# Splitting each 128-column score product of a scan kernel into four 32-column products on TensorE

## The chip, the cores and the metric

The kernel runs on one core of a Trainium2 chip. The metric is the device time of one execution in microseconds (us); lower is better. The time is a median over runs; the profile is one further execution, whose own time is given beside its span.

## The reference

One layer: a layer norm of `x` (4 sequences, 4096 tokens, 512 features), then the sum of `x`, a state-space mixer and a small feed-forward part. The mixer is what matters here. Per head (32 heads of 32 channels, 64 states) it computes a recurrence over tokens:

```
def step(h, inp):
    a_t, gb_t, c_t, x_t = inp
    h = a_t[:, :, None, None] * h + x_t[..., None] * gb_t[:, :, None, :]
    y = jnp.einsum('bhpn,bhn->bhp', h, c_t) + D[None, :, None] * x_t
```

`gb` (B) and `c` (C) are rotated by angles that depend on the token. Everything is float32.

## The kernel before

The recurrence is computed in chunks of T = 128 tokens. One iteration of the outer loop takes one chunk of each of the NB = 4 sequences (512 tokens); there are 32 iterations. In an iteration the 32 heads are handled in NG = 8 groups of HG = 4 heads, and each group in two halves i = 0 and 1 of two sequences each. The running number of a half is n = 2g + i + 1, so there are 16 halves an iteration and 512 in all. The order of work on each engine is written out by hand, with semaphores between engines.

For a half, TensorE does among other things:

- `products(it, n)` (L1092 on): the scores, for two sequences b, two head pairs q and two heads j of a pair: B (64 states x 128 source tokens, the stationary operand) against C (64 states x 128 tokens, moving). Head j uses rows 64 j to 64 j + 63 of the array, and its result goes to the PSUM bank `cbank[j]`. Eight matmuls, float32, recorded on L1108.
- `outputs(it, n)`: the masked scores against the inputs (eight matmuls of 128 rows x 32 columns of the array, L1128), then the carried state against C (eight matmuls of 64 rows x 32 columns, L1136; head h takes row half h mod 2 and column quarter h).
- between them `to_heads` (L1151) and `rotate` (L1177) of neighbouring groups, the transposes of `turn_x` (L1143), the input projections `project` (twelve float16 matmuls of 512 moving columns, L1080) and, once a group, four matmuls of the features (L1228).

A float32 matmul shows in the trace as two passes (two LDWEIGHTS and two MATMUL records); a float16 one and a transpose show as one. In the main loop the order on TensorE is, for each group g: products(2g+1); to_heads; rotate, project, rotate; outputs(2g+1); products(2g+2); turn_x; rotate; project; rotate; outputs(2g+2); the four matmuls of L1228. So products(2g+2) comes straight behind the L1136 matmuls of outputs(2g+1), and products(2g+1) straight behind L1228 of the group before (for g = 0, behind a projection).

VectorE multiplies the scores with the decays (`scores`, L842, two operations for each half), after which `outputs` of that half may run. It also adds rotated heads (L815), combines outputs (L853, L855) and, in the groups near the end of an iteration, refines the next chunk's layer-norm factors (L786 to L793).

A `wait_ge` on TensorE that is followed by a matmul is carried by that matmul's weight load; when several stand in a row, the others are instructions of TensorE's sequencer.

Of the kernel before, what the change touches and what calls it, by code (L numbers as in the profile page):

```python
# [30 lines left out]
NB, T = 4, 128  # L31
# [80 lines left out]
def mixer(nc, u, w_in, w_out, w_ffn, pcols, bout, mh_bias, consts, out, n_iter):  # L112
    with ExitStack() as ctx:
# [9 lines left out]
        def sem(name):  # L123
            return ctx.enter_context(nc.semaphore(name))
# [3 lines left out]
        def count(name, events, unit=1):  # L128
            c = Count(sem(name), events, unit)
            counts.append(c)  # L130
            return c
# [39 lines left out]
        bh = arena[:, 8 * TOK:12 * TOK].rearrange("p (s q t) -> p s q t", s=2, q=2)  # L171
        ch = arena[:, 12 * TOK:16 * TOK].rearrange("p (s q t) -> p s q t", s=2, q=2)
# [32 lines left out]
        cbank, ybank = (cA, cB), (y0, y1)  # L205
# [51 lines left out]
        rot_mm, head_ok = count("rot_mm", 4 * NG), count("head_ok", 4 * NG)  # L257
        mask_ok, cb_mm, exp_ok, s_mul = count("mask_ok", 2 * NG), count("cb_mm", 2 * NG), count("exp_ok", 2 * NG), count("s_mul", 2 * NG)

        pool_step, dve_step, sp_step = sem("pool_step"), sem("dve_step"), sem("sp_step")  # L260
        y_mm, t1_ok, yc_ok = count("y_mm", 2 * NG), count("t1_ok", 2 * NG), count("yc_ok", 2 * NG)
        cum_out, ecum_out = count("cum_out", 1, 16), count("ecum_out", 1, 16)
        ld_in = [count(f"ld_in{k}", len(range(k, 2 * NG, LD_SLOTS)), 16) for k in range(LD_SLOTS)]
# [809 lines left out]
        def _(pe):  # L1073
            mm = nc.tensor.matmul
# [19 lines left out]
            def products(it, n):  # L1094

                g, i = (n - 1) // 2, (n - 1) % 2
                pe.wait_ge(s_mul.sem, s_mul.at(it, n - 1))
                if n == 1:
                    pe.wait_ge(gw_ok.sem, gw_ok.at(it, 1))
                if i == 0:  # L1100
                    pe.wait_ge(head_ok.sem, head_ok.at(it, 4 * g + 4))
                    pe.wait_ge(ft_ok.sem, ft_ok.at(it, 1))
                for b in range(2):
                    for q in range(2):
                        for j in range(2):
                            r = slice(DS * j, DS * j + DS)
                            tok = (2 * i + b) * T
                            m = mm(cbank[j][:, (2 * q + b) * T:(2 * q + b + 1) * T], bh[r, g % 2, q, tok:tok + T],  # L1108
                                   ch[r, g % 2, q, tok:tok + T], start=True, stop=True, skip_group_check=True)
                m.then_inc(cb_mm.sem, 1)  # L1110

            def outputs(it, n):
# [78 lines left out]
            def main(it, pre):  # L1191
                n = it + 1
                for g in range(NG):
                    products(it, 2 * g + 1)
                    if g:
                        to_heads(it, g - 1)
# [7 lines left out]
                    elif pre:  # L1204
                        turn_u(n, 0)
                    outputs(it, 2 * g + 1)
                    products(it, 2 * g + 2)
                    if g + 1 < NG:
                        turn_x(it, g + 1)
# [172 lines left out]
```

## Time and profile before

| | us |
|---|---|
| median of 3 runs | 4645.53 (4643.86 to 4654.0) |
| the profiled execution, its own time | 4642.94 |
| span of the profiled execution | 4641.1 |
| TensorE matmul busy | 4460.1 |
| VectorE busy | 3891.3 |
| mean granted TensorE clock | 0.996 of full speed |

The span is what lies between the first and the last instruction; 1.8 us of the execution's time lie outside it. Ends of matmul records are modelled, so the argument goes by the starts of TensorE's instructions and by how many started in a stretch.

### The profile page before, as it was taken

What the parts mean: (1) busy time and instruction counts of PE and PEld (TensorE: products, weight loads), DVE (VectorE), ACT (ScalarE), POOL (GpSimd) and SP (SyncE); (2) the same over time, 40 slices, a digit from 0 to 9 for tenths busy, and PEclk for the clock granted to TensorE, in tenths of its full rate; (3) what the DMA queues carried; (4) which work ended last, traced back from release to release, by engine and by line L of the source; (5) the groups of instructions that cost most, each with busy time, mean ns of one, the idle gap of its engine ahead of it and who ended that gap; (6) DMA issues with size and microseconds to landing.
All of it is one profiled execution on the core that took longest, in us unless ns stands there. A gap on an engine that the chain in (4) does not pass through costs nothing.

```text
span 4641.1 us, 122269 instructions
## 1 busy us (share of the span) xinstructions
PE 4460.1 (96%) x42688; PEld 2830.2 (61%) x42688; DVE 3891.3 (84%) x6715; ACT 3168.5 (68%) x7496; POOL 1965.6 (42%) x1676
## 2 busy tenths in 40 slices
PE   1999999999999999999999999999999999999999
PEld 0566666666666666666666666666666666666665
DVE  6788888888888888888888888888888888888886
ACT  3677667666776777676767676766767666767675
POOL 3444344433444444444444444434444334444344
PEclk9999999999999999999999999999999999999999
DMA  4233322333223333223333233332233332233321
GB/s 128 78 118 105 95 75 89 120 111 97 90 70 113 118 106 98 79 81 120 117 98 98 69 100 120 111 98 86 75 113 118 102 97 76 88 120 112 97 92 66
DMA packets 364020, 457.24 MB, mean 99 GB/s; under 512 B 15268, under 2 KB 277668, under 8 KB 362916
## 3 DMA queue, kind: packets, MB, share of 16 engines
q1 hardware_dynamic: 363622, 450.86, 30.6%
q8 instruction: 382, 6.26, 0.6%
q14 instruction: 16, 0.12, 0.0%
HBM read 413.05 MB, written 37.75 MB: 97 GB/s over the span
## 4 chain that ended last, share of the span: by engine, by line
PE 86%; DVE 8%; issue 4%; SPq 1%; DMA 0%; DVEq 0%; ACT 0%; POOL 0%; ACTq 0%
PE bank L1080 29%; PE bank L1108 11%; PE bank L1128 6%; PE bank L1136 6%; PE bank L1249 5%; PE bank L1242 5%; PE bank L1241 5%; PE bank L1228 5%; PE bank L1177 5%; PE bank L1143 3%; PE bank L1151 2%; DVE arena L815 1%; DVE ld L842 1%; DVE x_lo L805 1%; PE bank L1089 1%
## 5 line engine op out<-in xcount | busy, mean ns | idle before, releaser
L542 ACT ACTIVATE ld<-ld,gw 128x128 f32<-128x128 f32 x3072 | 935.7, 389 | 7.3 <-issue 4.1
L1080 PE MATMUL bank<-x_hi,w_hi 128*128 128x512 f16 x2304 | 878.0, 381 | 17.1 <-DVE x_lo L805 11.7
L1080 PE MATMUL bank<-x_lo,w_hi 128*128 128x512 f16 x2304 | 875.5, 380 | 0.0
L1080 PE MATMUL bank<-x_hi,w_lo 128*128 128x512 f16 x2304 | 875.4, 380 | 0.0
L484 POOL TENSOR_TENSOR state<-state,dec 128x256 f32<-128x256 f32 x256 | 162.1, 633 | 1378.9 <-PE bank L1136 1356.2
L842 DVE TENSOR_TENSOR ld<-bank,ld 128x512 f32<-128x512 f32 x768 | 492.3, 682 | 169.8 <-PE bank L1108 167.9
L1108 PE MATMUL bank<-arena 64*128 64x128 f32 x8192 | 595.5, 285 | 19.5 <-issue 19.3
L1108 PEld LDWEIGHTS bank<-arena 64*128 64x128 f32 x8192 | 498.0, 187 | 117.0 <-issue 84.7
L557 ACT ACTIVATE sig<-bank,scales 128x512 f32<-128x512 f32 x256 | 175.9, 687 | 533.2 <-PE bank L1080 533.2
L469 POOL TENSOR_SCALAR_AFFINE_SELECT ld<-ld 128x1024 f32<-128x1024 f32 x384 | 420.1, 1103 | 224.1 <-DMA ld<-cum_all 224.1
L491 POOL TENSOR_TENSOR res<-res,bout_bc 128x512 f32<-128x512 f32 x128 | 178.3, 1393 | 756.1 <-DMA res<-in_u_dram 756.1
L815 DVE SCALAR_TENSOR_TENSOR arena<-bank,scales,bshare 128x512 f32<-128x512 f32 x512 | 380.6, 743 | 112.2 <-PE bank L1177 111.9
L815 DVE SCALAR_TENSOR_TENSOR arena<-bank,scales,cshare 128x512 f32<-128x512 f32 x512 | 380.1, 742 | 88.1 <-PE bank L1177 88.1
L1241 PE MATMUL bank<-wo_hi,arena_r 128*128 128x512 f32 x1024 | 422.4, 413 | 0.7 <-ACT arena_r L574 0.7
L551 ACT ACTIVATE x_t<-bank,scales 128x512 f32<-128x512 f32 x256 | 175.7, 686 | 351.0 <-PE bank L1080 341.8
L1242 PE MATMUL bank<-wo_r,arena_r 128*128 128x512 f32 x1024 | 404.0, 395 | 0.0
L455 POOL TENSOR_SCALAR arena<-x_t,pc 128x512 f32<-128x512 f32 x256 | 401.1, 1567 | 0.0
L1080 PEld LDWEIGHTS bank<-x_hi,w_lo 128*128 128x128 f16 x2304 | 225.1, 98 | 275.0 <-issue 3.9
L1177 PE MATMUL bank<-trig_h,rot 98*128 98x512 f16 x1024 | 383.6, 385 | 6.1 <-DVE rot L1057 5.5
L1080 PEld LDWEIGHTS bank<-x_lo,w_hi 128*128 128x128 f16 x2304 | 226.6, 98 | 263.5 <-issue 3.6
L1080 PEld LDWEIGHTS bank<-x_hi,w_hi 128*128 128x128 f16 x2304 | 226.0, 98 | 251.1 <-issue 18.6
L458 POOL TENSOR_TENSOR arena<-arena,yc 128x512 f32<-128x512 f32 x256 | 327.6, 1280 | 89.0 <-DVE yc L855 68.1
(164 smaller groups left out, 8998.5 us busy)
## 6 DMA issues: line engine op xcount, KB each, us to landing
ld<-cum_all SPq DMA_DIRECT2D x384, 512.0 KB, 5.0
ecum<-ecum_all SPq DMA_DIRECT2D x256, 256.0 KB
arena<-cum_all SPq DMA_DIRECT2D x128, 512.0 KB, 4.5
xn<-in_u_dram SPq DMA_DIRECT2D x32, 1024.0 KB, 6.8
res<-in_u_dram SPq DMA_DIRECT2D x128, 256.0 KB, 3.2
out_dram<-res SPq DMA_DIRECT2D x128, 256.0 KB, 2.1
arena<-in_w_in_dram SPq DMA_DIRECT2D x4, 1216.0 KB, 9.0
wo<-in_w_out_dram SPq DMA_DIRECT2D x1, 2048.0 KB
```

The lines of the kernel that those rows point to most:

```text
L455: nc.gpsimd.tensor_scalar(y[:, g, :], x_t[:, g % 2, :], col("D", g), None, ALU.mult).then_inc(dx_ok.sem, 1)
L458: nc.gpsimd.tensor_tensor(y[:, g, :], y[:, g, :], yc[:, :], ALU.add).then_inc(ysum_ok.sem, 1)
L469: nc.gpsimd.affine_select(out=v, in_=v, compare_op=ALU.is_ge, fill=BARRED, base=0, pattern=[[0, 2 * HG], [1, T]], channel_multiplier=-1).t ...
L542: e = nc.scalar.activation(v, v, ACT.Exp, bias=gw[:, 2 * i + b, h:h + 1])
L815: nc.vector.scalar_tensor_tensor(out=dst[:, g % 2, q, :], in0=bank[:, :], scalar=bias_down, in1=base[:, :], op0=ALU.mult, op1=ALU.add).the ...
L842: m = nc.vector.tensor_tensor(v, cbank[j][:, :].rearrange("p (q t) -> p q t", q=2), v, ALU.mult)
L1080: m = mm(bank[:, :], w[:, k, c0:c0 + P], x[:, k, :], start=(k == 0 and i == 0), stop=(k == KD - 1 and i == 2))
L1108: m = mm(cbank[j][:, (2 * q + b) * T:(2 * q + b + 1) * T], bh[r, g % 2, q, tok:tok + T], ch[r, g % 2, q, tok:tok + T], start=True, stop=Tr ...
L1128: mm(ybank[i][rows, b * T:(b + 1) * T], xs[:, g % 2, 0, 2 * i + b, rows], decay(n)[:, h, b * T:(b + 1) * T], start=True, stop=True, skip_g ...
L1177: mm(head_bank(g, q, which)[:, :], rot[0:NR, which, 2 * pair:2 * pair + 2, :].rearrange("p j n -> p (j n)"), trig[0:NR, :], start=True, st ...
L1241: mm(bank[:, :], y_hi[k][:, tok:tok + T], wo_hi[:, k, :], start=(k == 0), stop=False)
L1242: mm(bank[:, :], y_hi[k][:, tok:tok + T], wo_r[:, k, :], start=False, stop=False)
```

## The change

Each of the eight score matmuls of a half becomes four, each with 32 of the 128 source tokens as its stationary operand, against the same 128 moving columns. The four results go to the four quarters of the partitions of the same bank, so that the values land where they did. A half now has 32 score matmuls in place of eight. Also, a semaphore increment of TensorE stands behind the waits of `products`; nothing waits for it.

```diff
-        pool_step, dve_step, sp_step = sem("pool_step"), sem("dve_step"), sem("sp_step")
+        pool_step, dve_step, sp_step, pe_step = sem("pool_step"), sem("dve_step"), sem("sp_step"), sem("pe_step")
...
                     pe.wait_ge(head_ok.sem, head_ok.at(it, 4 * g + 4))
                     pe.wait_ge(ft_ok.sem, ft_ok.at(it, 1))
+                pe.sem_inc(pe_step, 1)
                 for b in range(2):
                     for q in range(2):
                         for j in range(2):
                             r = slice(DS * j, DS * j + DS)
                             tok = (2 * i + b) * T
-                            m = mm(cbank[j][:, (2 * q + b) * T:(2 * q + b + 1) * T], bh[r, g % 2, q, tok:tok + T],
-                                   ch[r, g % 2, q, tok:tok + T], start=True, stop=True, skip_group_check=True)
+                            for part in range(0, T, T // 4):
+                                m = mm(cbank[j][part:part + T // 4, (2 * q + b) * T:(2 * q + b + 1) * T],
+                                       bh[r, g % 2, q, tok + part:tok + part + T // 4], ch[r, g % 2, q, tok:tok + T],
+                                       start=True, stop=True, skip_group_check=True)
                 m.then_inc(cb_mm.sem, 1)
```

## Rows read from the trace of the kernel before

**Rows 1.** The page: busy time of the engines, and the granted clock in 40 slices
```profile
PE 4460.1 (96%) x42688; PEld 2830.2 (61%) x42688; DVE 3891.3 (84%) x6715; ACT 3168.5 (68%) x7496; POOL 1965.6 (42%) x1676
...
PEclk9999999999999999999999999999999999999999
```

**Rows 2.** The chain that ended last, whole span: shares by line
```profile
by line: PE bank L1080 29.0%; PE bank L1108 11.4%; PE bank L1128 5.6%; PE bank L1136 5.5%; PE bank L1249 5.2%; PE bank L1242 5.1%; PE bank L1241 5.1%; PE bank L1228 5.0%; PE bank L1177 4.7%; issue 4.2%; PE bank L1143 2.7%; PE bank L1151 2.4
```

**Rows 3.** TensorE: groups by line and shape (rows*columns of array, busy, mean ns)
```profile
L1108 PE MATMUL bank<-arena 64*128 64x128 f32 x8192 | 595.5, 285 | 19.5 <-issue 19.3
L1136 PE MATMUL bank<-arena,state 64*32 64x128 f32 x8192 | 328.0, 275 | 0.0
L1128 PE MATMUL bank<-ld,arena 128*32 128x128 f32 x6144 | 247.4, 279 | 8.9 <-DVE ld L842 8.1 <-issue 0.8
```

**Rows 4.** What TensorE waited for, whole span: total, times, longest
```profile
PE bank L1128 <- DVE arena L842: 34.8, 31, 1.1
PE bank L1108 <- issue: 19.3, 20, 2.0
PE bank L1080 <- DVE x_lo L805: 11.7, 32, 1.7
PE bank L1128 <- DVE ld L842: 8.1, 32, 1.4
```

**Rows 5.** TensorE in order of time, around a products of an even half
```profile
2014.18 0.64 PE L1136 MATMUL bank<-arena,state 64*32 64x128 f32 x16
2014.75 1.16 PE L1108 MATMUL bank<-arena 64*128 64x128 f32 x16
2015.84 0.66 PE L1143 MATMUL bank<-cst,x_t 128*128 128x128 f32 x4
```

**Rows 6.** The same, around a products of an odd half
```profile
2018.93 0.38 PE L1080 MATMUL bank<-x_hi,w_lo 128*128 128x512 f16 x1
2019.14 0.38 PE L1177 MATMUL bank<-trig_h,rot 98*128 98x512 f16 x1
2019.45 0.65 PE L1128 MATMUL bank<-ld,arena 128*32 128x128 f32 x16
2020.03 0.64 PE L1136 MATMUL bank<-arena,state 64*32 64x128 f32 x16
2020.60 1.12 PE L1228 MATMUL bank<-arena,feat_t 128*97 128x128 f32 x8
2021.64 1.16 PE L1108 MATMUL bank<-arena 64*128 64x128 f32 x16
2022.74 0.66 PE L1151 MATMUL bank<-feat,mh 97*64 97x128 f32 x8
```

**Rows 7.** L1128, stretch cut off at 2019.50, 2019.62 and 2019.73 us
```profile
2019.45 0.32 PE L1128 MATMUL bank<-ld,arena 128*32 128x128 f32 x4
2019.45 0.43 PE L1128 MATMUL bank<-ld,arena 128*32 128x128 f32 x8
2019.45 0.54 PE L1128 MATMUL bank<-ld,arena 128*32 128x128 f32 x12
```

**Rows 8.** L1108, stretch cut off at 2021.80, 2021.88 and 2021.98 us
```profile
2021.64 0.38 PE L1108 MATMUL bank<-arena 64*128 64x128 f32 x2
2021.64 0.49 PE L1108 MATMUL bank<-arena 64*128 64x128 f32 x4
2021.64 0.60 PE L1108 MATMUL bank<-arena 64*128 64x128 f32 x6
```

**Rows 9.** Weight loads of L1128, cut off at 2019.505 us
```profile
2019.45 0.16 PEld L1128 LDWEIGHTS bank<-ld,arena 128*32 128x32 f32 x8 [0.43 <-issue]
```

**Rows 10.** Sequencer instructions before (L1102) and behind (L1199) an iteration's first products
```profile
L1102 PEldq EVENT_SEMAPHORE  x1: 51/51/51, 554.5 to 554.5; - x1
...
L1199 PEldq ALU_OP  x1: 32/32/32, 554.6 to 554.6; - x1
```

**Rows 11.** VectorE and the busy time of a steady group
```profile
2017.66 1.28 DVE L842 TENSOR_TENSOR ld<-bank,ld 128x512 f32<-128x512 f32 x2
...
2128.49:2141.34 12.85, 12.85 (x148) 7.80 (x152) 10.84 (x20) 8.88 (x24) 6.97 (x7) 1.00 0.32 108
```

**Rows 12.** The chain in order of time, where VectorE refines the norm (start, us, what)
```profile
2034.57 1.12 PE bank L1108 x16
...
2038.53 1.33 DVE nt L788
...
2045.54 0.69 DVE arena L842
...
2046.35 0.64 PE bank L1128 x16
```

## The prediction, made before the kernel was changed

> **What bounds the kernel now.** I read the page first: TensorE is busy 96% of the span, VectorE 84%, and the granted clock is at full speed (2.4 GHz) in every slice [rows 1]. The chain of waits agrees: its shares are nearly all TensorE lines, and the score matmuls, L1108, hold 11.4% of it [rows 2]. What TensorE waits for in the main loop is small: 34.8 us before L1128 for VectorE, 31 times, and a few us elsewhere [rows 4]. So nearly everything that is taken from a group of matmuls comes off the end.
>
> Then I read TensorE in order of time. Its groups touch without a wait: a half's products start at 2014.75 and the next group at 2015.84, 1.09 us; in the other kind of half it is 2021.64 to 2022.74 [rows 5, 6]. 512 calls at 1.09 are 558 us, 12.0% of 4641; the chain has 11.4%, 529 us, so 29 us, some 27 calls, lie off it.
>
> **Whether the array has room.** This decides what splitting can give. The form of L1108 is 64 rows by 128 columns: two tiles, which together are the whole array, so it isn't half idle [rows 3]. Cutting the same stretch off at growing ends shows how tiles run: L1128, with four tiles of 128x32, starts four passes, then four more every 0.11 us [rows 7]; L1108 starts two, then two more every 0.11 [rows 8]. So a tile takes a pass every 0.11 us whatever its width, and distinct tiles run beside each other. Before, a half has 8 products x 2 passes = 16 passes on 2 tiles: 8 rounds. After, it has 32 x 2 = 64 passes on 8 tiles: again 8 rounds. The streaming is worth nothing either way; what is left are the edges of the group.
>
> **Edges, step by step.**
>
> 1. First round. L1128 runs 4 rounds in 2019.45 to 2020.03, 0.58 us [rows 6], which is 4 x 0.11 and 0.14 for the edges (change of the array's form, first weights). L1108 runs 8 rounds in 1.09: 8 x 0.11 and 0.21. The 128-column loads make its edge longer. Next to the L1128 group, eight rounds are 0.58 + 4 x 0.11 = 1.02, and starting eight tiles in place of four spreads a round by some 0.02 more: 1.04. That saves about 0.055 a call, in all 512.
> 2. Form of the array. From an L1080 (128x128) to L1177 (98x128, the whole array too) starts are 0.21 apart, from that L1177 to L1128 (128x32) 0.31 [rows 6], 0.09 to 0.10 more; every change of form has it. The new products are 64x32, and so is L1136 [rows 3], which stands straight ahead of the products in every even half [rows 5]. There the change of form is gone, and with it the edge of 0.14 (weights are loaded during the last round of L1136): 1.04 - 0.14 = 0.90 in place of 1.09, 0.19 a call, in 256 calls. The trace has no pair of groups of the same small form, so this is bounded: nothing at the worst (the 0.20 between the last start of L1136 and the next group stays), 0.14 at the most. I take the 0.14, since between groups of one form (L1080 and L1177) the trace shows no gap at all.
>
> The Trainium skill, "TensorEngine Tiling (Array Packing)", Key Properties, says that changing the tiling mode, and not just the tile, drains the array. By that page the even halves lose their drain, as in the sum; without it, the sum would be 36 us smaller.
>
> 3. The number of instructions. Each call has 48 more passes, so 96 more records, on TensorE. At its start L1128 gets 8 loads and 4 matmuls off within 0.055 us [rows 7, 9]: under 5 ns a record. A round of eight tiles has 16 records, 0.075 us, under the 0.11 of a pass, so it is hidden beneath the streaming. With no cover (over 0.11 a round) it would decide; see the rivals. The sequencer has to bring a product every 0.88 / 32 = 27 ns. Where an iteration starts, eight products lie between its instruction at 554.5 and the next at 554.6 [rows 10], with rounding less than 0.2 us including 0.05 of the first itself, so at most 19 ns each. It keeps up, with not much proven to spare.
> 4. The semaphore increment. It makes the sequencer wait where before a weight load waited. In even halves its wait is the one that L1128 has had already, and 1.1 us of L1128 and L1136 cover it. In odd halves it lies under L1136 and L1228. At an iteration's first products, there is no cover, and the queued products wait behind it: one more sequencer instruction, about 0.1 us, 32 times: 3 us lost. Who waits for these is VectorE's L842 alone.
>
> **What lies on the path.** Step 1: 256 odd calls x 0.055 = 14 us. Steps 1 and 2 together: 256 even calls x 0.19 = 49 us. Sum 63. Off the path is the even call beside which VectorE refines the norm: there the chain runs over VectorE from 2035 to 2046 and L1128 comes 1.12 us after TensorE is free [rows 12]; this is the 34.8 us of 31 waits [rows 4], and about the 27 calls that the chain lacks. Less 32 x 0.19 = 6, less 3 for step 4: 54 us. In the other groups VectorE is next to be late. A steady group takes 12.85 us, of which it is busy 10.84 [rows 11]; the change takes off 0.25, and its L842 at 2017.66 is done at 2018.94, 0.51 ahead of L1128 at 2019.45 [rows 6, 11]. Even if nothing of VectorE's moved up, 0.19 is less than 0.51. So it doesn't bind.
>
> From the profiled execution, 4642.9 - 54 = 4589; the median of the runs stands 2.6 us above it, so I say 4590, 1.2% less. What a measurement of this kernel can tell from no change is about 0.2%, 9 us.
>
> **Rivals.**
>
> - As above: 4590, own range 4574 to 4606 (the edges are known to 0.01 us or 5 us in all, and a term of the path may be off by 10). Chance 0.60.
> - The array pays its edge even between groups of one form: 256 x 0.14 = 36 us come back, less those 32 calls: 4590 + 31 = 4621. For it: no small same-form pair is in the trace. Against it: the extra 0.09 shows exactly where forms change. Chance 0.12.
> - Nothing changes: edges depend on the group, not on form and column count, or a wait on VectorE takes the time: 4637 to 4654. The margin of 0.51 speaks against the latter. Chance 0.07.
> - Slower, the other side: fewer than eight tiles run at once. Nowhere does the trace have more than four at work: L1136 has eight tiles of that form but uses only four, and gains nothing on L1128, 0.57 against 0.58 [rows 6]. If the queue does not look past the passes that wait for a busy tile far enough to reach the fifth to eighth tile, or the sequencer brings a product less often than every 27 ns, then rounds of four mean 16 rounds: + 8 x 0.11 = 0.88 a call, less the 0.055 or 0.19 saved: 512 x 0.88 - 63 = +388, to about 5030. It decides from the point where a round of eight tiles takes over about 0.125 us (where 8 rounds eat the 54 us saved: 54 / 512 / 8 = 0.013 over 0.11). Chance 0.13.
> - In between: rounds stretched a little by the issue of 16 records or by the loads: 4655 to 4850. Chance 0.05. Faster than my range, since idle tiles start earlier than I count: under 4574, chance 0.03.
>
> The Trainium skill speaks against the change in "TensorE: Matmul & The Clock Gate", Part 1, which gives about 62 ns of sequencer time for each MATMUL where it decodes them in software. An estimate by that page: 32 products x 62 ns = 1.98 us a call in place of 1.09, and 512 calls of it are 456 us more, near the slower rival. This case's rows, at most 19 ns a product [rows 10], do not agree with it.
>
> **Range and chances.** The first three cases hold 0.79, from 4574 to 4654. Taking a little off the far end of "same" and with some of the in-between case, 4572 to 4652. Faster: 0.60 + 0.12 + 0.03 = 0.75; same 0.07; slower 0.18.
>
> **What would show it.** In the trace after, L1108 should be 64x32 with x32768 records each of loads and matmuls; its stretch, cut off at growing ends, should start eight passes every 0.11 us; from its first start to the next group 1.04 us in odd halves, and in even halves the start of L1108 should come about 0.11 us after the last start of L1136 in place of 0.20, with L1143 some 0.19 earlier after L1136 than now. L1108's share of the chain should fall from 11.4% to near 10.2%. VectorE's waits for L1108 should hardly grow. The prediction is wrong if rounds hold fewer than eight passes or last over 0.12 us, if the gap behind L1136 stays at 0.20, or if L1128 begins to wait for L842 in steady groups.

## The result, and the profile after

The change makes the kernel faster by 0.7%: 4616.06 us median of 6 runs against 4645.85, ratio 0.9932, 95% interval 0.9919 to 0.9946. That is about 30 us where 54 to 56 were forecast: the time lies in the stated range, 4572 to 4652, but outside the one that the forecast's main case gave for itself, 4574 to 4606, and the gain is just over half of what the sum gave. The time lies nearest to the second case (4621).

In the lists after, the products stand on L1110 (L1108 before), the L1128 matmuls on L1131, the carried-state matmuls on L1139 (L1136 before), the features on L1231 (L1228), the transposes on L1146 (L1143) and `to_heads` on L1154 (L1151).

The page, the products' groups by shape and the chain's shares, to be read beside [rows 1, 2, 3]:

```profile
span 4615.8 us, 171684 instructions
...
PE 4426.2 (96%) x67264; PEld 2804.4 (61%) x67264; DVE 3886.7 (84%) x6715; ACT 3168.7 (69%) x7496; POOL 1974.0 (43%) x1676
```
```profile
L1110 PE MATMUL bank<-arena 64*32 64x128 f32 x32768 | 640.9, 274 | 23.4 <-issue 23.1
```
```profile
by line: PE bank L1080 28.9%; PE bank L1110 11.0%; PE bank L1131 5.6%; PE bank L1139 5.2%; PE bank L1252 5.2%; PE bank L1245 5.1%; PE bank L1244 5.1%; PE bank L1231 5.1%; PE bank L1180 4.7%; issue 4.6%; PE bank L1146 2.7%; PE bank L1154 2.4
```

Four times as many matmul records, the form 64x32, TensorE still the bound. The products' share of the chain fell to 11.0% only, where 10.2% was expected.

TensorE in order of time, first an even half (beside [rows 5]):

```profile
2001.49 0.65 PE L1131 MATMUL bank<-ld,arena 128*32 128x128 f32 x16
2002.06 0.51 PE L1139 MATMUL bank<-arena,state 64*32 64x128 f32 x9
2002.31 0.29 PE L1110 MATMUL bank<-arena 64*32 64x128 f32 x1
2002.31 0.28 PE L1139 MATMUL bank<-arena,state 64*32 64x128 f32 x2
2002.33 0.29 PE L1110 MATMUL bank<-arena 64*32 64x128 f32 x1
2002.33 0.27 PE L1139 MATMUL bank<-arena,state 64*32 64x128 f32 x1
2002.33 0.31 PE L1110 MATMUL bank<-arena 64*32 64x128 f32 x2
2002.41 0.29 PE L1139 MATMUL bank<-arena,state 64*32 64x128 f32 x4
2002.44 1.21 PE L1110 MATMUL bank<-arena 64*32 64x128 f32 x60
2003.59 0.33 PE L1146 MATMUL bank<-cst,x_t 128*128 128x128 f32 x1
```

The gap of 0.20 us behind the carried-state matmuls is gone, and more than that: four products start while these still run. The trace doesn't name tiles; by the code, the carried-state matmuls leave four of the eight idle, and four products is what those can take. From the first carried-state matmul to the transposes it is 1.53 us, against 1.66 [rows 5]. Taken to the nanosecond from the starts, the median of all 256 such stretches (224 end at the transposes, the others at a projection or at other outputs) is 1.523 against 1.663: 0.140 saved of the 0.19 expected.

Then an odd half (beside [rows 6]), and the same products cut off at growing ends, from 2009.45 to 2010.30 (beside [rows 7, 8]). The second number of a line runs to a modelled end, so steps between these lines are near those between starts only where the passes' modelled lengths are equal:

```profile
2008.35 1.11 PE L1231 MATMUL bank<-arena,feat_t 128*97 128x128 f32 x8
2009.39 1.16 PE L1110 MATMUL bank<-arena 64*32 64x128 f32 x64
2010.48 0.33 PE L1154 MATMUL bank<-feat,mh 97*64 97x128 f32 x2
```
```profile
2009.39 0.34 PE L1110 MATMUL bank<-arena 64*32 64x128 f32 x8
2009.39 0.45 PE L1110 MATMUL bank<-arena 64*32 64x128 f32 x16
2009.39 0.56 PE L1110 MATMUL bank<-arena 64*32 64x128 f32 x24
2009.39 0.67 PE L1110 MATMUL bank<-arena 64*32 64x128 f32 x32
2009.39 0.83 PE L1110 MATMUL bank<-arena 64*32 64x128 f32 x40
2009.39 0.94 PE L1110 MATMUL bank<-arena 64*32 64x128 f32 x48
2009.39 1.05 PE L1110 MATMUL bank<-arena 64*32 64x128 f32 x56
2009.39 1.16 PE L1110 MATMUL bank<-arena 64*32 64x128 f32 x64
```

Here nothing is gained to speak of: 1.09 us to the next group, as before (medians 1.086 and 1.092). The second fence shows where to look. Eight passes do come every 0.11 us, as forecast, but from the 32nd to the 40th the step is 0.16, of which 0.02 is the longer modelled length of the 40th. By the starts, the last pass of the fifth round comes 0.139 us behind the last of the fourth, and that of the sixth 0.131 behind; the rounds around them take 0.109. That is 0.03 and 0.02 too much, 0.05 together. Looked at singly, the eight starts of each of the first four rounds are 7 ns apart; in the fifth, the loads of new products come at 2009.824, .841, .857, .874, .891, .907 and .924, one each 16 to 17 ns. 32 passes are 16 products: the first 16 run tightly, the 17th comes in time (its load at 2009.744), and the 18th is late.

The waits of TensorE, beside [rows 4]:

```profile
PE bank L1131 <- DVE arena L842: 39.9, 31, 1.3
PE bank L1110 <- issue: 23.1, 22, 2.3
PE bank L1131 <- DVE ld L842: 8.7, 33, 1.4
```

Of the waits for VectorE only the one beside the norm has grown by more than 1 us, 34.8 to 39.9: there VectorE sets the pace, and the 0.14 of this even half is given back (32 x 0.14 = 4.5).

### The profile page after: what moved, and what is told of

Same layout as the page of the kernel before. It is cut to its first block, busy times and chain, and to the rows that moved or that the text cites. A ratio compares the mean times of both kernels' runs of the same rounds, so it can differ in the third digit from the quotient of the medians.

```text
span 4615.8 us, 171684 instructions
## 1 busy us (share of the span) xinstructions
PE 4426.2 (96%) x67264; PEld 2804.4 (61%) x67264; DVE 3886.7 (84%) x6715; ACT 3168.7 (69%) x7496; POOL 1974.0 (43%) x1676
## 4 chain that ended last, share of the span: by engine, by line
PE 85%; DVE 8%; issue 5%; DMA 1%; SPq 1%; DVEq 0%; ACT 0%; POOL 0%; ACTq 0%; POOLq 0%
PE bank L1080 29%; PE bank L1110 11%; PE bank L1131 6%; PE bank L1139 5%; PE bank L1252 5%; PE bank L1245 5%; PE bank L1244 5%; PE bank L1231 5%; PE bank L1180 5%; PE bank L1146 3%; PE bank L1154 2%; DVE arena L815 1%; DVE ld L842 1%; DVE x_lo L805 1%; PE bank L1089 1%
## 5 line engine op out<-in xcount | busy, mean ns | idle before, releaser
L1110 PE MATMUL bank<-arena 64*32 64x128 f32 x32768 | 640.9, 274 | 23.4 <-issue 23.1
L842 DVE TENSOR_TENSOR ld<-bank,ld 128x512 f32<-128x512 f32 x768 | 492.7, 683 | 170.9 <-PE bank L1110 170.9
L1110 PEld LDWEIGHTS bank<-arena 64*32 64x32 f32 x32768 | 504.1, 105 | 70.4 <-issue 38.1
```

What stands on the lines that cost most here:

```text
L842: m = nc.vector.tensor_tensor(v, cbank[j][:, :].rearrange("p (q t) -> p q t", q=2), v, ALU.mult)
L1110: m = mm(cbank[j][part:part + T // 4, (2 * q + b) * T:(2 * q + b + 1) * T], bh[r, g % 2, q, tok + part:tok + part + T // 4], ch[r, g % 2, ...
```

## The experiments

What was to be told apart: does the gain come from the array's form alone (theory A), and is the odd halves' missing gain a matter of how many products TensorE can have under way (theory W), or of eight narrow tiles getting in each other's way (theory L)? The diffs are against the changed kernel, except where another is named.

**Even halves alone.** `size` is used for `T // 4` in the loop, its bounds and its slices in all the kernels below.

```diff
+                size = T // 4 if i else T
-                            for part in range(0, T, T // 4):
+                            for part in range(0, T, size):
```

> Only the even halves (whose score products stand straight behind the L1136 matmuls of the same 64x32 form) are split by four; the odd halves keep eight products of 64x128. Theory A (the whole gain comes from the array's form staying the same between the carried-state matmuls and the products; the split in itself gives nothing): about 30 us faster than before, ratio 0.993, as the full change; the even stretch from the first carried-state matmul to the transposes is 1.52 us as after the change, against 1.66 before. Theory B (each half gives its part, as the edges were summed in the prediction): 3/4 of the change's gain, about 23 us, ratio 0.995.

Measured: 4616.67 us against 4643.55, ratio 0.9945 (0.9933 to 0.9957). The even stretch is 1.524 us. Theory B's 0.995 is inside the interval and theory A's 0.993 just below its lower end, so the time alone does not confirm A. The next run separates them.

**Odd halves alone.**

```diff
+                size = T if i else T // 4
```

> Only the odd halves, whose products stand behind four matmuls of the whole array, are split by four. Theory A: nothing, ratio 0.9995 to 1.0005; the stretch from the first product to the next group stays at 1.09 us, because from the fifth round on passes start 16 to 17 ns apart and not 7. Theory B: 256 x 0.055 = 14 us faster, ratio 0.997.

Measured: 4644.3 us, ratio 0.9998 (0.9989 to 1.0006); the stretch is 1.087 us. The split by four behind a group of another form is worth nothing, and theory B's 0.997 is outside the interval. It also shows that the number of tiles doesn't remove the gap: here eight tiles of 64x32 follow the features' 128x97, and the first product starts 0.20 us behind the last feature matmul, as before. What is left of theory A's "gives nothing" the next run tells.

**Odd halves by two.**

```diff
+                size = T if i else T // 2
```

> The odd halves' products are split by two (64 source positions, 64x64 form, four tiles, 16 products a half); the even halves are whole. Theory W (TensorE holds about 17 products between fetching and the end of their second pass, and brings further ones only as those end, one each 17 ns): 16 products fit, so all rounds stay tight, 4 passes within 20 ns every 0.109 us, and a call is 0.16 + 6 x 0.109 + 0.02 + 0.20 = 1.03 us in place of 1.09; 256 x 0.06 = 15 us faster than before, ratio 0.9967. Theory L (narrow weight loads or results of several tiles get in each other's way in the array): 32 passes spread in part too, call 1.06 to 1.09, ratio over 0.998.

Measured: 4630.49 us, ratio 0.9974 (0.9963 to 0.9985). The ratio is theory W's 0.9967 within its interval, which reaches to theory L's "over 0.998" too; the stretch decides. It is 1.034 us, as theory W said, and so are the starts, cut off from 2002.52 to 2003.42:

```profile
2002.46 0.34 PE L1111 MATMUL bank<-arena 64*64 64x128 f32 x4
2002.46 0.45 PE L1111 MATMUL bank<-arena 64*64 64x128 f32 x8
2002.46 0.56 PE L1111 MATMUL bank<-arena 64*64 64x128 f32 x12
2002.46 0.67 PE L1111 MATMUL bank<-arena 64*64 64x128 f32 x16
2002.46 0.78 PE L1111 MATMUL bank<-arena 64*64 64x128 f32 x20
...
2002.46 0.99 PE L1111 MATMUL bank<-arena 64*64 64x128 f32 x28
2002.46 1.10 PE L1111 MATMUL bank<-arena 64*64 64x128 f32 x32
```

Eight rounds of four, each 0.11 behind the other to the end, and no longer step. With 16 products the edge is as short as the prediction had taken it for 32. So a split does give its 0.055 us behind a group of another form, and with 32 products something takes it back: theory A's "the split in itself gives nothing" holds only for the split by four. This run has fewer products and fewer, wider tiles at once, so by itself it doesn't decide between W and L. Against L speaks the change's own trace, in which eight tiles run tightly for four rounds; the experiment with another order, below, keeps the eight tiles and the 32 products.

**Even halves by four, odd halves by two.**

```diff
+                size = T // 4 if i else T // 2
```

> Even halves split by four, odd halves by two. Theories A and W together: the sum of the two parts, 30 + 15 = 45 us faster than before, ratio 0.990, so about 15 us faster than the change. Theory L: as the change, 0.993.

Measured: 4595.48 us, ratio 0.9895 (0.9881 to 0.9909). The parts alone gave 27 and 13 us, and together they give 48 (42 to 55), where 45 were expected: they add up within the noise. This version beats both kernels, and its interval does not touch that of the change.

**Both halves by two.**

```diff
+                size = T // 2
```

> All halves split by two (64x64, four tiles). The even halves' products then have another form than the carried-state matmuls ahead of them (64x32). Theory A says that the gap of 0.20 us behind the last carried-state matmul is back and no product starts among them; theory W that every call is 1.03 us in place of 1.09. Together: 512 x 0.06 = 31, less 2 for the calls beside the norm, 29 us faster than before, ratio 0.9937. If the gain of the change hung on the number of tiles and not on the form, the even halves would lose nothing against the change and the ratio would be 0.990.

Measured: 4620.98 us, ratio 0.9944 (0.9931 to 0.9957), with the forecast 0.9937 inside and 0.990 outside. An even half of it:

```profile
2010.86 0.64 PE L1140 MATMUL bank<-arena,state 64*32 64x128 f32 x16
2011.43 1.10 PE L1111 MATMUL bank<-arena 64*64 64x128 f32 x32
2012.47 0.66 PE L1147 MATMUL bank<-cst,x_t 128*128 128x128 f32 x4
```

All sixteen passes of the carried-state matmuls are done before a product starts; the gap is back (0.64 less the modelled 0.27 of one pass puts the last start at 2011.23, 0.20 ahead of the product). From 2010.86 to 2012.47 it is 1.61 us, against 1.53 for four tiles more and the same form. In this kernel every 64x64 tile overlaps one that the carried-state matmuls use, so that no product starts among them would follow from that alone. The 0.20 would not: in the change, on the tiles that these matmuls have used last, the products start 0.109 us behind them (2002.435 to 2002.544), one pass, and here it is 0.09 more. The odd halves alone had that gap with eight tiles. So it is the form, and not the tile count, that removes the gap. The Trainium skill, "TensorEngine Tiling (Array Packing)", Key Properties, says that a change of tiling mode drains the array; by it, this gap and the lack of one in the change were to be expected, and both traces agree.

**The semaphore increment alone**, against the kernel before:

```diff
+                pe.sem_inc(pe_step, 1)
```

> The products are whole as before; only the semaphore increment behind their waits is added. The prediction has it at 3 us slower at most (0.1 us at each of the 32 first products of an iteration); rival: it empties TensorE's queue in every half and costs 0.05 us or more a call, 25 us, ratio 1.005.

Measured: 4644.5 us against 4647.45, ratio 0.9993 (0.9984 to 1.0003); both stretches as before, 1.092 and 1.663 us. It costs nothing that these runs can tell.

**Another order of the same 32 products.**

```diff
-                for b in range(2):
-                    for q in range(2):
-                        for j in range(2):
+                for j in range(2):
+                    for b in range(2):
+                        for q in range(2):
```

> The change with its 32 products in another order: first the 16 of head j = 0 (the four tiles of the upper row half), then the 16 of j = 1. The same work and the same tiles. Theory W with places freed at the end of a product's second pass: the first 17 places hold only one product of the lower row half, the next ones come at 0.43 us and later, the last pass starts near 1.25 us, a call is 1.45 us in odd halves and as much longer in even ones; 512 x 0.36 = about 185 us slower than the change, near 4800. If a place were freed when the second pass starts: 1.18 us a call, near 4665. If the queue were no limit: 4616 as the change.

Measured: 4804.88 us, ratio 1.034 (1.0322 to 1.0358). An odd half, cut off from 2111.45 to 2112.70:

```profile
2111.38 0.31 PE L1111 MATMUL bank<-arena 64*32 64x128 f32 x4
2111.38 0.42 PE L1111 MATMUL bank<-arena 64*32 64x128 f32 x8
2111.38 0.53 PE L1111 MATMUL bank<-arena 64*32 64x128 f32 x12
2111.38 0.64 PE L1111 MATMUL bank<-arena 64*32 64x128 f32 x16
...
2111.38 0.84 PE L1111 MATMUL bank<-arena 64*32 64x128 f32 x25
2111.38 0.91 PE L1111 MATMUL bank<-arena 64*32 64x128 f32 x32
...
2111.38 1.13 PE L1111 MATMUL bank<-arena 64*32 64x128 f32 x48
2111.38 1.24 PE L1111 MATMUL bank<-arena 64*32 64x128 f32 x52
2111.38 1.34 PE L1111 MATMUL bank<-arena 64*32 64x128 f32 x56
2111.38 1.45 PE L1111 MATMUL bank<-arena 64*32 64x128 f32 x60
2111.38 1.56 PE L1111 MATMUL bank<-arena 64*32 64x128 f32 x64
```

At first four passes a round, then a stretch of more, 16 passes in the 0.2 us from 0.91 to 1.13, and at the end four a round again. By the order in the code these are the upper tiles alone, both row halves, and the lower tiles alone. The call takes 1.494 us, near the 1.45 that a place freed at the end of the second pass gives, and far from 1.18 and 1.09. The times of single loads agree in detail: the 18th product of the change loads 0.300 us after the second pass of the first product started (2009.524), and the 26th 0.300 after that of the ninth (2009.742); in this kernel the 22nd, 26th and 30th load 0.300 to 0.301 after the second pass of the 5th, 9th and 13th (2111.726, 2111.945 and 2112.163). Theory L would not make this order slower, since fewer tiles are at work at a time in it. It is 17 places each time, in two kernels that differ only in the order. The forecast of 1.45 us was off in one thing, so that part of its nearness is luck: the lower half began with four products at once at 2111.86, not with one at the start. The 17th loads only right behind the first pass of the 12th (2111.855); why it doesn't pass those ahead of it earlier, though its tile is idle, the runs don't settle.

**The feature matmuls between the outputs**, so that the odd halves' products follow their own form too, in groups 0 to 6:

```diff
+            def features(it, g, pre):
...
             def outputs(it, n, between=lambda: None):
...
                            decay(n)[:, h, b * T:(b + 1) * T], start=True, stop=True, skip_group_check=True)
+                between()
...
-                    outputs(it, 2 * g + 2)
+                    outputs(it, 2 * g + 2, (lambda: features(it, g, pre)) if g + 1 < NG else lambda: None)
```

> The change, and the four feature matmuls (L1228 before) are moved in groups 0 to 6 from behind the carried-state matmuls to ahead of them. Then the odd halves' products also stand straight behind matmuls of their form. Theory A: 224 more calls lose an edge of 0.14 us, 31 us more, 4585. Against it works that VectorE's combining (L853) comes 1.05 us later and that the feature matmuls may have to wait for VectorE's scaled inputs; if VectorE becomes late by that, the gain is given back: 4616 or slower.

Measured: 4704.03 us, ratio 1.0122 (1.0107 to 1.0137), slower than before. The edge did go: products and carried-state matmuls now stand together 480 times, with a median of 1.523 us. But VectorE became late, as TensorE's waits and then VectorE's show:

```profile
PE bank L1124 <- DVE arena L826: 68.6, 190, 0.6
PE bank L1144 <- DVE ld L842: 47.7, 96, 1.4
PE bank L1144 <- DVE arena L842: 29.1, 32, 0.9
```
```profile
DVE yc L853 <- PE bank L1153: 342.1, 384, 1.2
```

The feature matmuls wait for VectorE's scaled inputs 190 times, and L842 (96 waits of the second line, 33 in the change) holds up steady halves now. The second fence has VectorE's own wait: VectorE waits 342 us for the outputs that come a group of feature matmuls later, more than before (first line) and in the change (second line):

```profile
DVE yc L853 <- PE bank L1136: 99.3, 250, 0.6
DVE yc L853 <- PE bank L1139: 87.7, 186, 0.7
```

Summed over the trace, the stretches from the outputs of an even half to `to_heads`, with the features and the next odd half's products in them, are 52 us longer than in the change, although the shortest, 3.14 us, has the 0.14 saved (3.28 in the change). The stretches ahead of the outputs, where the waits for L842 are, are 32 us longer. That is nearly all of the 89 us between the two spans. Next to TensorE, VectorE is the engine with the least slack, busy 10.84 of 12.85 us in a group [rows 11], and the outputs reach it later by the feature matmuls, some 1.04 us [rows 6].

The change without its semaphore increment was not tried.

## Why the prediction was right, and where its size was off

The direction and the main mechanism were right; the size was not. The stated range holds the measured time because it also took in the cases "the edge is paid all the same" and "nothing changes". The main case's own range, 4574 to 4606, misses 4616, and one of the prediction's own signs of being wrong came: two rounds of an odd half last over 0.12 us (0.139 and 0.131). That the time was inside is in part luck.

**The bound, and whether the array has room.** Right. 64 passes on eight tiles take eight rounds, as 16 on two did, and behind the first, apart from the late fifth and sixth, a round takes 0.109 us, against 0.112 with the 128-column loads. That more tiles are at work brings nothing in itself; the odd halves alone measured 0.9998.

**Step 2, the form of the array.** Right in kind: the edge is gone where L1139 stands ahead, and only there, and the lower bound of nothing is refuted. The chosen value, 0.14, is near: from both halves by two (1.606 us, another form) to the change (1.523, the same form) an even stretch falls by 0.083, and 32 products cost an odd half 0.052 more than 16 (1.086 against 1.034). If they cost an even half as much, the form is worth 0.135; this last is an estimate. The products even start earlier than forecast, among the carried-state matmuls; that gains nothing, since the last tile to be free sets the end.

**Step 1, the first round, is the term that was mis-sized.** It said that "starting eight tiles in place of four spreads a round by some 0.02 more: 1.04. That saves about 0.055 a call, in all 512". The reasons given there hold. With loads of 128 columns the second passes start 0.213 us behind the first ones, with 64 columns 0.160 and with 32 columns 0.133 ([rows 8] hide this, since the modelled length of a first pass is 0.37 us and that of a second 0.27). And eight tiles start within 0.046 us where four take 0.020: 0.026 for the 0.02. Split by two, a call took 1.034 us, the forecast 1.04. With 32 products the saving is 0.006 in an odd half, not 0.055, because the fifth and sixth rounds are late by 0.05 together; in an even half 0.05 is missing as well, 0.140 for 0.19. The term left this out, since it took the tight rounds to go on to the end.

**Step 3, the number of instructions, missed why.** It asked whether the records of a round fit in 0.11 us and whether the sequencer brings a product within 27 ns. Both hold: new products come each 16 to 17 ns. What it did not ask is how long a product holds its place. About 17 are under way, and a place comes free only some 0.30 us after the product's second pass has started. With 8 products a half this never showed, nor with 16 split by two; with 32 the fifth and the sixth round end late, by 0.05 us together. The slower rival named this limit ("if the queue does not look past the passes that wait"), but as all or nothing; in the order written the 17 places do reach all eight tiles. Written in the other order, they don't, and the rival comes true in part: 4805 us.

The Trainium skill, "TensorE: Matmul & The Clock Gate", Part 1, gives TensorE's queue a depth of 64 with a partial reorder window. The traces show that some 17 products, 34 loads and 34 passes, are under way; whether that is the same limit no run here shows.

**Step 4, the increment.** It was put at 3 us lost; measured alone, nothing (0.9993, 0.9984 to 1.0003).

**The path and the sum.** With the measured terms: 256 x 0.006 + 256 x 0.140 = 37 us, less 5 for the wait beside the norm (34.8 to 39.9) gives 32. The shortest iteration of the trace, from first product to first product, went from 140.52 to 139.52 us, 1.00 x 32 = 32. The medians differ by 29.8, with an interval of 25 to 38. The two spans differ by 25.3 only; 3.8 of the rest is in stalls of changing length that no releaser explains (23.1 us against 19.3, up to 2.3 us each). That VectorE would not become late in steady groups was right in the change; the last experiment shows that handing it its outputs some 1 us later is enough to make it late.

**The rivals.** The second, no gain from the form, gave the time nearest the measured one (4621 against 4616) with the wrong mechanism: there the gain was to be the 0.055 of step 1 in every call, and this is the part that nearly all failed to come. A time alone would have confirmed it; the starts in the trace, and the two halves run apart, refute it.

## What to carry to other kernels

Count passes per tile before splitting a matmul: where the tiles together already fill the array, more and smaller ones stream no faster. What can be gained is at the edges of a group: the change of form, 0.14 us here, and the shorter first weight loads, 0.055, as long as there are not more than some 17 products. So give neighbouring small matmuls the same form, and otherwise take the coarser split: in this kernel four parts where the neighbour has that form and two where it hasn't (ratio 0.9895 for the mix, 0.9932 for four everywhere). Order products so that any dozen or so in a row reach all the tiles; the same 32 in another order, where the first 16 stay on four tiles, took 4% more time than the change.

## What the runs showed of the hardware

- TensorE has about 17 float32 products under way at once (each two loads and two passes). A further one loads 0.300 us after the second pass of the one 17 places ahead has started, and then one comes each 16 to 17 ns (change, 2009.824 to 2009.924; the same 0.300 to 0.301 in the kernel of another order). That is the upper limit: in the other order the 17th did not reach its idle tile until the first pass of the 12th had started (2111.855).
- Matmuls of two different groups, of one form and on different tiles, run among each other: four products started at 2002.31 to 2002.35 while the carried-state matmuls of L1139 started theirs up to 2002.44.
- The gap between groups of different form is 0.20 us from the last start to the first with 64x32 and 64x64 too, though both use 64 rows (the both-by-two kernel). It is 0.20 as well from 128x32 to 64x32 and from 128x97 to 64x32 (change).
- The packets of the instruction queue rose from 382 to 574. The stalls of the products that no releaser explains (19.3 us before, 23.1 in the change) do not go with them: they were 29.2 us with the increment alone and 382 packets.
